# The sums' reciprocal and the row factors move from VectorE to GpSimd

**Profiler page.** One profiled execution on the slowest core, in us unless ns is written; L12 is line 12 of the kernel. 1 busy time (PEld: TensorE's weight loads), 2 busy tenths in 40 slices (PEclk: granted clock), 3 DMA queues, 4 the chain that ended last, 5 costly groups with the idle time before them and its releaser, 6 DMA issues.

```text
span 1112.3 us, 37846 instructions
## 1 busy us (share of the span) xinstructions
PE 1091.3 (98%) x12324; PEld 1025.3 (92%) x12324; DVE 1055.4 (95%) x4235; ACT 886.7 (80%) x3858; POOL 827.9 (74%) x1159
## 2 busy tenths in 40 slices
PE   6899999999999999999999999999999999999998
PEld 5789999999999999999999999999999999999996
DVE  5899999999999999999999999999999999999986
ACT  4787887887887888788788888878878878887875
POOL 5677877877877877877777778778778778778754
PEclk9999999999999999999999999999999999999999
DMA  5377787787777777877877877877877877778764
GB/s 188 94 240 232 237 266 227 244 261 224 254 253 227 258 241 231 258 245 226 268 235 224 269 228 234 267 230 237 264 223 250 257 226 255 247 228 256 226 201 142
DMA packets 147379, 260.56 MB, mean 234 GB/s; under 512 B 16240, under 2 KB 131184, under 8 KB 147184
## 3 DMA queue, kind: packets, MB, share of 16 engines
q1 hardware_dynamic: 129328, 160.62, 44.7%
q10 hardware_dynamic: 17856, 97.53, 28.6%
HBM read 134.61 MB, written 123.47 MB: 232 GB/s over the span
## 4 chain that ended last, share of the span: by engine, by line
PE 94%; ACT 3%; DVE 2%; issue 1%; POOL 1%; DMA 0%; ACTq 0%; POOLq 0%
PE ps_turn L445 70%; PE ps_scores L496 10%; PE ps_turn L507 8%; PE ps_turn L458 5%; ACT probs L708 2%; DVE scores L867 1%; ACT qk_t L681 0%; POOL h_rows L334 0%; DMA x_in<-in_x 0%; PE ps_turn L614 0%; PE ps_scores L458 0%; PE ps_scores L445 0%; POOL rstd L327 0%; ACT attn_t L736 0%; DVE h_lo L854 0%
## 5 line engine op out<-in xcount | busy, mean ns | idle before, releaser
L708 ACT ACTIVATE probs<-scores,minus_max 128x128 f32<-128x128 f32 x1536 | 597.7, 394 | 107.5 <-DVE minus_max L867 107.5
L350 POOL TENSOR_TENSOR probs<-probs,factor 128x512 f32<-128x512 f32 x381 | 386.2, 1042 | 263.1 <-DVE factor L900 263.1
L867 DVE CUSTOM_DVE_ANT_0 scores<-ps_scores,adj_in 128x128 f32<-128x128 f32 x1536 | 334.5, 286 | 4.4 <-PE ps_scores L496 3.7
L708 ACT ACTIVATION_READ_ACCUMULATOR probs<-scores,minus_max 128x1 f32 x1536 | 294.8, 192 | 0.0
L885 DVE STREAM_TRANSPOSE turned<-probs 128x1536 f32<-128x1536 f32 x125 | 221.8, 1774 | 0.4 <-POOL probs L350 0.4
L876 DVE TENSOR_REDUCE max_abs<-scores 128x12 f32<-128x1536 f32 x128 | 221.7, 1732 | 0.0
L445 PE MATMUL ps_turn<-h_hi,w_k_hi 128*128 128x256 f32 x576 | 167.8, 291 | 4.8 <-DVE h_lo L854 3.2
L445 PE MATMUL ps_turn<-h_hi,w_q_hi 128*128 128x256 f32 x576 | 167.2, 290 | 4.0 <-DVE h_lo L854 4.0
L445 PE MATMUL ps_turn<-h_hi,w_q_lo 128*128 128x256 f32 x576 | 162.6, 282 | 0.0
L445 PE MATMUL ps_turn<-h_lo,w_q_hi 128*128 128x256 f32 x576 | 162.5, 282 | 0.0
L445 PE MATMUL ps_turn<-h_lo,w_k_hi 128*128 128x256 f32 x576 | 162.2, 282 | 0.0
(11 more groups left out here) (86 smaller groups left out, 2374.0 us busy)
## 6 DMA issues: line engine op xcount, KB each, us to landing
aside<-turned SPq DMA_DIRECT2D x500, 192.0 KB, 4.9
attn_t<-aside ACTq DMA_DIRECT2D x124, 768.0 KB, 5.9
x_in<-in_x SPq DMA_DIRECT2D x128, 192.0 KB, 6.3
out_rows_dram<-out_rows SPq DMA_DIRECT2D x128, 192.0 KB, 4.3
adj_in<-in_adj SPq DMA_DIRECT2D x128, 64.0 KB, 5.4
turned<-aside SPq DMA_DIRECT2D x1, 768.0 KB, 5.4
w_q<-in_L_gnn_Wq SPq DMA_DIRECT2D x1, 576.0 KB, 5.3
w_k<-in_L_gnn_Wk SPq DMA_DIRECT2D x1, 576.0 KB, 6.4
```

The source lines that it names most:

```text
L350: nc.gpsimd.tensor_tensor(probs[:, b, of, :], probs[:, b, of, :], factor[:, b, of].unsqueeze(2).to_broadcast([128, quads, nodes]), ALU.mul ...
L708: last = nc.scalar.activation(probs[:, b, h, :], scores[:, b, h // quads, h % quads, :], ACT.Exp, scale=-1.0, bias=minus_max[:, b, h // qu ...
L867: last = nc.vector.tensor_tensor_reduce(out=scores[:, graph % 2, t, j, :], in0=ps_scores[j][:, t * nodes:(t + 1) * nodes], in1=adj_in[:, p ...
```

**Starting point.**

- time, median of 3 runs: 1113.95 us (1113.77 to 1114.33)
- the profiled execution's own time: 1114.1 us
- its span: 1112.3 us
- TensorE (PE) busy: 1091.3 us, 98%
- VectorE (DVE) busy: 1055.4 us, 95%
- ScalarE (ACT) busy: 886.7 us, 80%
- GpSimd (POOL) busy: 827.9 us, 74%

**Reference program.**

```python
h = jnp.maximum(_layernorm(x, axis=-1), 0.0)
q = (h @ Wq.T).reshape(B, N, 12, 32)             # k alike; v = h @ Wv.T + bv
a = jnp.einsum('bnhd,bmhd->bhnm', q, k) * SCALE + adj[:, None, :, :]
pad_mask = jnp.all(a == 0, axis=-1)
a = jnp.where(pad_mask[..., None], -jnp.inf, a)
a = jnp.nan_to_num(jax.nn.softmax(a, axis=-1))
o = jnp.einsum('bhnm,bmhd->bnhd', a, v).reshape(B, N, 384)
return x + o @ Wo.T + bo
```

**Patch.** A tile `minus_ones` (12 columns of -1.0) and a tile `alive` are added. VectorE writes `alive` (1 where the greatest absolute value of a row is over 0, else 0) right behind that maximum. GpSimd raises the sums to the power -1 and multiplies by `alive`, ahead of each normalisation. VectorE's reciprocal and its factor operation are gone from its step and from its last steps.

```diff
+            def factors(graph):                       # on GpSimd
+                b = graph % 2
+                wait(pool, s_attn, tiles * (graph - 1))
+                pool.wait_ge(s_exp, graph + 1)
+                nc.gpsimd.tensor_tensor(inverse[:, b, :], sums[:, b, :], minus_ones[:], ALU.pow).then_inc(s_inverse, 1)
+                pool.wait_ge(s_inverse, graph + 1)
+                pool.wait_ge(s_alive, graph + 1)
+                nc.gpsimd.tensor_tensor(factor[:, b, :], inverse[:, b, :], alive[:, b, :],
+                                        ALU.mult).then_inc(s_factor, 1)
...
             def step(s):                              # on GpSimd
                 if there(s - 1):
+                    factors(s - 1)
                     normalise(s - 1)
...
-            def invert(graph):                        # on VectorE
+            def live_rows(graph):
                 b = graph % 2
-                dve.wait_ge(s_exp, graph + 1)
-                nc.vector.reciprocal(inverse[:, b, :], sums[:, b, :]).then_inc(s_inverse, 1)
-
-            def factors(graph):
-
-                b = graph % 2
-                dve.wait_ge(s_inverse, graph + 1)
                 dve.wait_ge(s_abs, graph + 1)
-                wait(dve, s_attn, tiles * (graph - 1))
-                nc.vector.scalar_tensor_tensor(out=factor[:, b, :], in0=max_abs[:, b, :], scalar=0.0,
-                                               in1=inverse[:, b, :], op0=ALU.is_gt,
-                                               op1=ALU.mult).then_inc(s_factor, 1)
+                nc.vector.tensor_scalar(alive[:, b, :], max_abs[:, b, :], 0.0, None, ALU.is_gt).then_inc(s_alive, 1)
...
             def step(s):                              # on VectorE
-                if there(s - 1):
-                    invert(s - 1)
                 if there(s + 7):
                     statistics(s + 7)
-                if there(s - 1):
-                    factors(s - 1)
                 if there(s + 7):
                     mean(s + 7)
...
                 if there(s):
                     zero_rows(s)
+                    live_rows(s)
```

More of the change, by code:

```diff
@@ L90, in attention_layer @@
         minus_one = sb("minus_one", [1])
+        minus_ones = sb("minus_ones", [HEADS])
         eps_column = sb("eps_column", [1])
@@ L120, in attention_layer @@
         sums = sb("sums", [2, HEADS])
+        alive = sb("alive", [2, HEADS])
         inverse = sb("inverse", [2, HEADS])
@@ L174, in attention_layer @@
         s_abs = sem("s_abs")
+        s_alive = sem("s_alive")
         s_inverse = sem("s_inverse")
@@ L386, in _ @@
             nc.gpsimd.memset(minus_one[:], -1.0).then_inc(s_constants, 1)
+            nc.gpsimd.memset(minus_ones[:], -1.0).then_inc(s_constants, 1)
             nc.gpsimd.memset(eps_column[:], EPS).then_inc(s_constants, 1)
@@ L391, in _ @@
                                     channel_multiplier=1).then_inc(s_constants, 1)
-            pool.wait_ge(s_constants, 4)
+            pool.wait_ge(s_constants, 5)
             for graph in range(4):
@@ L400, in _ @@
                 step(s)
+            factors(graphs - 3)
             normalise(graphs - 3)
@@ L404, in _ @@
             add_bo(graphs - 3)
+            factors(graphs - 2)
             normalise(graphs - 2)
@@ L407, in _ @@
             add_bo(graphs - 1)
+            factors(graphs - 1)
             normalise_last(graphs - 1, LAST_TILES[-1])
@@ L636, in step @@
                     project_v(s)
-            pe.wait_ge(s_constants, 4)
+            pe.wait_ge(s_constants, 5)
             transpose_h(-4)
@@ L943, in finish @@
                 g = graphs
-                invert(g - 3)
-                factors(g - 3)
                 for j in range(quads):
@@ L948, in finish @@
                 zero_rows(g - 2)
+                live_rows(g - 2)
                 make_out(g - 7)
@@ L955, in finish @@
                 bias_scores(g - 1, 3)
-                invert(g - 2)
-                factors(g - 2)
                 zero_rows(g - 1)
+                live_rows(g - 1)
                 make_out(g - 6)
@@ L962, in finish @@
                 rest_of_o(g - 4)
-                invert(g - 1)
-                factors(g - 1)
                 normalise_last(g - 1, LAST_TILES[0])
```

**After the run.** New time over old: 1.0924, so slower.

The changed kernel takes 1217.09 us (1215.7 to 1217.49), the kernel before 1114.06 us beside it: a ratio of 1.0924, 95% interval 1.0911 to 1.0938. That is 103 us more, or 1.63 us for every two steps (103 / 63 pairs of steps).

A forecast was written before the change was run, and what follows sets the result against it. The prediction took TensorE to bound the steady loop, with GpSimd's added work fitting its free time. It summed 1113.95 minus 0 to 0.5 us to 1113.6 us, range 1111 to 1270 us.

The forecast's parts named there:

- TensorE bounds the steady loop: Steady loop: TensorE is busy 300.00 of 300.00 us, so some 0.25 us per step saved on VectorE is off the critical path.
- the other steps' slack: Steps other than the one read, where the transpose started right when the products ended; to help absorb up to 1 us.
- The power over 12 columns costs 0.7 to 1.5 us: GpSimd's new power: at 0.7 to 1.5 us it fits the 2.0 us free per step, keeping GpSimd under the step.
- its other way: Price of the power on GpSimd: each further column costs 0.356 us, so 12 columns take 4.5 us.
- The transpose slips by up to 1 us: VectorE's transpose after normalisation: starts up to 1 us later, absorbed by VectorE's freed time and slack in other steps.
- Slower only if GpSimd's step outgrows TensorE's: GpSimd's step: a power above 1.8 us makes GpSimd the bound in part; chance 0.42 for slower by over 0.2%.
- The way to the other side: GpSimd's step: power 4.5 us, step 11.1 us, 2.7 us over TensorE's, about 1450 us over 126 steps; no own chance.
- A few tenths back in the tail: Tail after the steady loop: the shorter way past VectorE returns a few tenths of a us.
- The likeliest case: Whole kernel: time within 0.2% of the kernel before, chance 0.48.

**Why the prediction was wrong.**

The main cause: GpSimd's power over 12 columns takes 2.29 us where VectorE's reciprocal took 0.23 us, and it stands in a loop through ScalarE, GpSimd and VectorE, over two steps, that had almost no room: VectorE, which works in program order, stood waiting for the normalised probabilities for 125.0 us in all (0.4 us before), and what it does behind that wait came later. With the reciprocal alone put back on VectorE, and the product and the comparison left as changed, the kernel took 1116.12 us in place of 1217.09 us.

- *TensorE bounds the steady loop, so time taken from VectorE, some 0.25 us per step, pays nothing.* TensorE was busy for 300.00 of 300 us of the kernel before, and no run tests the saved time apart. The saving itself was mis-sized: VectorE's busy time fell from 1055.4 to 1052.3 us, 0.02 us per step, as the comparison took 0.17 us of what the reciprocal (0.23 us) and the factor operation (0.15 us) freed, and the statistics behind them took 0.55 us in place of 0.50 us; the rest of the difference stays open. And the full TensorE hid that a second loop stood just behind: from a graph's last sum over factor, normalisation (3.04 us), transpose and VectorE's later work to the exponentials of the graph two on, close to TensorE's 16.8 us. A sign of it was the transpose, which in nearly every second step started 0.03 us after the products had ended; the prediction read this and counted on the other steps' slack.
- *The power over 12 columns costs 0.7 to 1.5 us.* Mis-sized: it takes 2.29 us. One column takes 0.54 us, six take 1.35 us and 12 take 2.29 us, so a further column costs 0.16 us. The forecast guessed at 0.01 to 0.09 us a column, with 0.356 us as its other way.
- *The transpose slips by up to 1 us, which VectorE's freed time and the other steps' slack absorb.* This is the step that failed, whatever the power costs. With the power over half the columns, and VectorE's reciprocal over the others, the power took 1.35 us, inside the assumed range, the way to the normalisation grew by 1.04 us, and the kernel took 1160.3 us, 46 us over the kernel before. What slipped was VectorE's place in its program: standing at the transpose, it held up the output addition, the greatest absolute values and then the next graph's biased scores, for which ScalarE waited. In the changed kernel the way from last sum to normalisation grew by 1.99 us (0.82 to 2.81 us), and two steps by 1.63 us; only about 0.36 us was absorbed. There was little to absorb it with: in the kernel before VectorE was busy for 291.90 of 300 us, 0.45 us idle in two steps, and the change freed next to nothing. The 63 pairs of steps make 1.63 us into the 103 us.
- *Slower only if GpSimd's step outgrows TensorE's (11.1 us per step, 1450 us).* The way to the other side was right in its first link, dear columns, though at under half the feared price per column, and GpSimd's step did outgrow TensorE's, 9.04 against 8.4 us, as the prediction expected of a power above 1.8 us. But that gives about 1195 us, and the bound was not the one named. Taking 1.0 us of other work from every step of GpSimd left the changed kernel at 1216.29 us. GpSimd's occupancy is a lower, second bound: the same power and product, added to the kernel before at the end of GpSimd's step, where nothing reads what they write, cost 60 us (1174.38 us). Moving the transpose behind VectorE's later work, with all of GpSimd's work kept, gave 1194.73 us, GpSimd's 9.04 us per step without a gap; moving it and dropping the v bias too gave 1118.63 us.
- *A few tenths back in the tail.* Not seen apart; the steady loop's loss covers the difference.

The time lies inside the range of 1111 to 1270 us, but that is luck: no term of the prediction leads to 1217 us, the range's upper end was not worked out, and the strongest way to the other side, at 1450 us, lay outside it. The likeliest case was no change, and the chance of a slower kernel stood below it at 0.42.

**What to carry to other kernels.**

An engine that is busy all the time doesn't show that other engines have room: look for where an in-order engine waits and what stands behind that wait, follow it round to the same instruction for a later tile, and compare the length of that loop with the step. A releaser that lands 0.03 us before its reader starts, as here ahead of the transpose, is a link without room, even where no wait is listed. Latency added on such a loop came back here in every turn, 1.63 of 1.99 us, though every engine on it had idle time. Before moving an operation, take its price from a row of the same width on the new engine, or measure it at two widths.

**What the runs showed of the hardware.**

- A power on GpSimd in float32 over 128 partitions: 0.542 us for one column, 1.351 us for six, 2.293 us for 12, about 0.16 us a column, against 0.002 us a column for a product (0.192 us for one, 0.213 us for 12). The one-column power has the exponent -0.5, the others -1. On a constant tile 12 columns took 2.288 us.
- Where GpSimd stood waiting for ScalarE's last sum in the steady loop, its power started 0.14 to 0.15 us after that had landed; VectorE's reciprocal had started after 0.03 us.
- A release that comes just in time need not appear in the list of waits: in the kernel before, the transpose started 0.03 to 0.04 us behind the products in 56 of 62 steps, the distance at which it also started in the changed kernel after standing idle for 1.57 us, while the list gave it 0.4 us of waiting in all.
